# Row tiles for the w2_lo products of the 64 rest channels, and y_hi of these channels kept twice

**Profile.** One profiled execution on the slowest core, in us unless ns is written; L12 is line 12 of the kernel. 1 busy time (PEld: TensorE's weight loads), 2 busy tenths in 40 slices (PEclk: granted clock), 3 DMA queues, 4 the chain that ended last, 5 costly groups with the idle time before them and its releaser, 6 DMA issues.

```text
span 282.5 us, 4393 instructions; the slowest of 8 cores (278.7 to 282.5 us)
## 1 busy us (share of the span) xinstructions
PE 271.2 (96%) x1562; PEld 243.3 (86%) x1562; DVE 231.2 (82%) x409; ACT 133.6 (47%) x250; POOL 56.2 (20%) x74
## 2 busy tenths in 40 slices
PE   7889999999989899999899999999999999999994
PEld 5679999999989887888889899999889888888882
DVE  2689999999887688889797979996668888888873
ACT  4567677777654683224354528674117622222200
POOL 0014333687425100000121203343200000000000
PEclk9999999999999999999999999999999999999999
DMA  6999999999994401788999999699794176666667
GB/s 160 310 337 268 318 279 231 255 341 213 277 239 115 81 0 56 265 184 290 298 254 338 290 303 321 209 237 229 147 271 165 66 257 224 226 222 229 225 223 227
DMA packets 50981, 64.85 MB, mean 230 GB/s; under 512 B 10768, under 2 KB 46224, under 8 KB 50960
## 3 DMA queue, kind: packets, MB, share of 16 engines
q1 hardware_dynamic: 42256, 58.29, 71.0%
q10 hardware_dynamic: 8704, 6.29, 7.9%
HBM read 33.12 MB, written 31.46 MB: 229 GB/s over the span
## 4 chain that ended last, share of the span: by engine, by line
PE 62%; DMA 18%; DVE 11%; SPq 2%; ACT 2%; issue 2%; POOL 1%; ACTq 0%; DVEq 0%
PE ps_h L335 13%; DMA x<-xt_dram 9%; PE ps_o L377 8%; PE ps_o L395 6%; PE ps_o L403 6%; PE ps_o L396 6%; PE ps_o L404 6%; PE ps_o L411 6%; DMA out_dram<-x 6%; PE ps_h L336 6%; DVE xlo L573 4%; DVE hid_lo L594 2%; DVE x L639 2%; DMA cols_rest<-rows 2%; PE ps_f L348 2%
## 5 line engine op out<-in xcount | busy, mean ns | idle before, releaser
L335 PE MATMUL ps_h<-w1s,xhi 128*128 128x384 f32 x384 | 111.9, 359 | 1.3 <-DVE xlo L647 0.9
L336 PE MATMUL ps_h<-w1s,xlo 128*128 128x192 f32 x384 | 96.1, 250 | 0.0
L639 DVE SCALAR_TENSOR_TENSOR x<-ps_o,b_cols,x 128x512 f32<-128x512 f32 x96 | 69.1, 746 | 17.5 <-PE ps_o L411 17.4
L335 PEld LDWEIGHTS ps_h<-w1s,xhi 128*128 128x128 f32 x384 | 72.2, 188 | 3.9 <-DVE w1s L645 2.0
L336 PEld LDWEIGHTS ps_h<-w1s,xlo 128*128 128x128 f32 x384 | 73.3, 191 | 0.1
L573 DVE TENSOR_TENSOR xlo<-x,xhi 128x768 fp32r<-128x768 f32 (+1 forms) x65 | 63.1, 974 | 7.0 <-ACT xhi L453 6.8
L453 ACT ACTIVATE xhi<-x 128x768 fp32r<-128x768 f32 (+1 forms) x65 | 52.4, 815 | 26.2 <-DMA x<-xt_dram 16.9
L701 POOL TENSOR_TENSOR diff<-hid 128x192 f32<-128x192 f32 x30 | 21.3, 711 | 119.0 <-ACT hid L461 118.9
L395 PE MATMUL ps_o<-y_rest,w_hi 128*128 128x512 f32 x96 | 38.4, 400 | 0.3 <-DVE x L639 0.3
L403 PE MATMUL ps_o<-y_hi,w_hi 128*128 128x512 f32 x96 | 38.1, 397 | 0.0
L404 PE MATMUL ps_o<-y_hi,w_lo 128*128 128x512 f32 x96 | 38.1, 396 | 0.0
(11 more groups left out here) (46 smaller groups left out, 267.2 us busy)
## 6 DMA issues: line engine op xcount, KB each, us to landing
x<-xt_dram SPq DMA_DIRECT2D x30, 768.0 KB, 8.8
out_dram<-x SPq DMA_DIRECT2D x30, 768.0 KB, 5.4
rows<-filt ACTq DMA_DIRECT2D x32, 192.0 KB, 6.8
cols<-rows SPq DMA_DIRECT2D x16, 256.0 KB, 6.7
cols_rest<-rows SPq DMA_DIRECT2D x16, 128.0 KB, 7.0
out_dram<-x SPq DMA_DIRECT2D x6, 256.0 KB, 3.0
x<-xt_dram SPq DMA_DIRECT2D x3, 384.0 KB, 7.9
x<-w1t_dram SPq DMA_DIRECT2D x2, 288.0 KB, 4.1
```

Source lines behind the costliest of these rows:

```text
L335: nc.tensor.matmul(h[:, 0:2 * D], hi, w1s[:, k, :], start=k == 0, stop=False)
L336: ins = nc.tensor.matmul(h[:, D:2 * D], lo, w1s[:, k, 0:D], start=False, stop=k == KC - 1)
L639: nc.vector.scalar_tensor_tensor(x_unit, ps_o[u % O_BANKS][:].rearrange("p (t n) -> p t n", t=GTILES), b2_cols[:, k:k + 1], x_unit, ALU.ad ...
```

**Starting point.**

| what | before |
|---|---|
| median of three runs (lowest to highest) | 284.36 us (284.09 to 286.2) |
| the profiled execution's own time | 284.37 us |
| its span, slowest core (all cores) | 282.5 us (278.7 to 282.5) |
| TensorE busy (PE) / weight loads (PEld) | 96% / 86% |
| VectorE busy (DVE) | 82% |
| ScalarE busy (ACT) | 47% |
| GpSimd busy (POOL) | 20% |
| granted TensorE clock, mean of any core | 0.998 to 1.000 |
| TensorE's waits, all that the profile names | 7.2 us |

**Computes.**

```python
xs = jnp.einsum('bhwc,dc->bhwd', x, W1) + b1      # 768 -> 192 channels
xs = jax.nn.gelu(xs, approximate=False)
xs = fft_low(xs)       # abs of the real part of a 2-D low pass over h and w (64 x 64)
xs = jnp.einsum('bhwd,cd->bhwc', xs, W2) + b2     # 192 -> 768 channels
return x + xs
```

**Change tried.** In each unit the full matmul by w2_lo over the rest channels is dropped. In its place two units (k and k + 1) have their w2_lo products of the rest channels issued one behind the other: unit k on the rows 0 to 63 of TensorE's array, unit k + 1 on the rows 64 to 127, each with 64 contraction rows, 128 output channels and 512 columns, into two PSUM banks. Both need y_hi of the rest channels in their own half of the partitions, so ScalarE writes a new tensor, y_twice, with four activations of 64 x 256 for each group. The product w2_lo x y_lo of the rest channels is no longer computed. The units of a group are issued in pairs. For the first group the order is written out. On GpSimd the corner sum is accumulated in two steps straight into corner_acc, without the tensor diff.

```diff
+        y_twice = sb("y_twice", [P, 2, GTILES, WW // 2, 2, RW], F32R)
...
                 nc.tensor.matmul(o[:], w2_hi[:, 1, c], both, start=True, stop=False)
-                nc.tensor.matmul(o[:], w2_lo[:, 1, c], both, start=False, stop=False)
+
+            def rest_lo_products(b, k):
+
+                if k == 0:
+                    pe.wait_ge(s_ytwice, b + 1)
+                for n in range(2):
+                    own = slice(n * DR, (n + 1) * DR)
+                    o, c = ps_o[(KC * b + k + n) % O_BANKS], slice((k + n) * P, (k + n + 1) * P)
+                    hi = y_twice[own, b % 2, :, :, :, :].rearrange("p t w v n -> p (t w v n)")
+                    nc.tensor.matmul(o[:], w2_lo[own, 1, c], hi, start=False, stop=False, tile_position=(n * DR, 0))
...
-                    early = BLOCKS_FIRST if n == 0 else ()
-                    for k in early:
+                    first = blocks[0]
+                    if n == 0:
+                        for k in BLOCKS_FIRST:
+                            rest_products(n, k)
+                        for k in BLOCKS_FIRST:
+                            hi_products(n, k)
+                        rest_products(n, 1)
+                        rest_lo_products(n, 0)
+                        rest_lo_products(n, 2)
+                        hi_products(n, 1)
+                        first = HALF + 1
+                        for k in range(first):
+                            lo_product(n, k)
+                    for k in range(first, blocks[1], 2):
                         rest_products(n, k)
-                    for k in early:
-                        hi_products(n, k)
-                    for k in range(*blocks):
-                        if k not in early:
-                            rest_products(n, k)
-                            hi_products(n, k)
-                        lo_product(n, k)
+                        rest_products(n, k + 1)
+                        rest_lo_products(n, k)
+                        for u in range(k, k + 2):
+                            hi_products(n, u)
+                            lo_product(n, u)
...
+            def double_rest(b):
+                for v in range(2):
+                    for n in range(2):
+                        own, half = slice(v * DR, (v + 1) * DR), slice(n * DR, (n + 1) * DR)
+                        ins = nc.scalar.activation(y_twice[half, b % 2, :, :, v, :], y_of(cols_rest, b % GROUPS)[own], ACT.Abs)
+                ins.then_inc(s_ytwice, 1)
+
...
             def split_y(b):
                 split_rest(b)
+                double_rest(b)
...
                         if m == REST_BANKS + 0:
                             split_rest(GROUPS * n)
+                        if m == REST_BANKS + 1:
+                            double_rest(GROUPS * n)
...
-                    nc.gpsimd.tensor_tensor(diff[:], hid[:, a % 2, 0, :], hid[:, a % 2, 1, :], ALU.subtract).then_inc(s_diff, 1)
-                    pool.wait_ge(s_diff, a - i)
-                    nc.gpsimd.tensor_tensor(corner_acc[:, 0:D], corner_acc[:, 0:D], diff[:], ALU.add).then_inc(s_acc, 1)
+                    nc.gpsimd.tensor_tensor(corner_acc[:, 0:D], corner_acc[:, 0:D], hid[:, a % 2, 0, :], ALU.add).then_inc(s_half, 1)
+                    pool.wait_ge(s_half, a - i)
+                    nc.gpsimd.tensor_tensor(corner_acc[:, 0:D], corner_acc[:, 0:D], hid[:, a % 2, 1, :], ALU.subtract).then_inc(s_acc, 1)
```

More of the change, by code:

```diff
@@ L132, in lowpass_kernel @@
         filt = sb("filt", [P, FILT_SLOTS, 2, D])
-        diff = sb("diff", [P, D])
         corner_acc = sb("corner_acc", [P, D + DR])
@@ L183, in lowpass_kernel @@
         s_cols_rest = [sem(f"cols_rest_loaded{c}") for c in range(len(CHUNKS))]
-        s_diff = sem("corner_diff")
+        s_half = sem("corner_acc_first_tile")
         s_acc = sem("corner_acc_done")
@@ L194, in lowpass_kernel @@
         s_yrest_hi = sem("y_rest_hi_ready")
+        s_ytwice = sem("y_rest_hi_twice_ready")
         s_yrest = sem("y_rest_ready")
@@ L543, in _ @@
                         split_rest(REST_IN_A[n])
+                        double_rest(REST_IN_A[n])
                     if n in MAIN_IN_A:
```

**Effect.** The kernel now needs 4.4% more time.

The change made the kernel slower. It took 298.08 us (median of six runs) against 285.44 us for the kernel before, measured beside it (median of six, 284.09 to 287.65). Every ratio here leaves out runs over 1.5% above the fastest of their kernel or with one half of the cores behind at a lower clock, of the changed kernel's six the one in which four cores stood at a mean granted clock of 0.82 to 0.88; the other five took 297.01 to 298.91 us. The ratio is 1.0435 with a 95% interval of 1.0394 to 1.0476, about 12.4 us.

What follows compares the result with a forecast made beforehand. The prediction took TensorE to bound the last layer, busy all 7.00 us of a 7 us window. Its terms, -9.4 + 0.7 + 0.3 + 1.0 = -7.4 us, gave 277.0 us, range 272.5 to 288 us.

Steps and rivals of the forecast that it cites:

- The two tiles stream together and pay 0.235 us: Last layer, TensorE: a pair of half-height matmuls costs about 0.235 us for 0.47 us before, at most 11.3 us saved.
- 0.04 us a pair for the second tile's weights and the change between shapes: Last layer, TensorE: some 0.04 us a pair taken off the saving of at most 11.3 us, leaving -9.4 us.
- The expected 9.4 us gain: Last layer, TensorE: 48 pairs of half-height matmuls replace 96 full w2_lo matmuls over the rest channels, -9.4 us.
- The rival, in which each change empties the array: Each full-array/row-tile change costs 0.16 us, twice a pair: 0.555 us a pair, 290.5 us; chance 1 in 4.
- ScalarE's four activations cost 0.7 us in the first image's stage Y and 0.3 us in the second's: Stage Y: activations, 1.66 us a group, stand ahead of y_hi; first image loses 0.7 us, second 0.3 us.
- VectorE tight, and x reloaded too late, 1 us, called a guess: Last layer: VectorE's 5.8 us a group is tight, second image's reloaded x waits for its stores; 1 us lost.
- the forecast 6.4: Last layer: a group was to take about 6.4 us after the change, with VectorE's 5.8 us in it.

**Why the prediction was wrong.**

The main cause of the outcome is the cost of changing the array's shape. TensorE steps from one full 512-column matmul to the next every 0.235 us, in the kernel before and after. The change issues 48 pairs of row tiles and, but for two pairs in a row in the first group, puts full matmuls between one pair and the next. In the last stage a pair took 0.61 us and the two full matmuls that it replaces 0.47 us. With full-height matmuls put back over the same doubled operand and all else kept, the time from stage Y to the last matmul fell from 195.4 to 188.7 us; the kernel before takes 184.4 us there. So 6.7 of the 11.0 us lost on cores at full clock are the tiles' own. The forecast was a gain of 7.4 us and the outcome a loss of about 12.4 us; some 16 of these 20 us lie in the term of the second item below.

- *The two tiles stream together and pay 0.235 us.* Right. With every pair of tiles issued twice, two units took 2.74 us for 2.49, 0.24 us for a whole second pair.
- *0.04 us a pair for the second tile's weights and the change between shapes.* This is the step that failed: no row stood behind the 0.04 us, and the term was undersized almost ten times. It measured 0.38 us: 0.10 us more than a step going in, 0.19 us more on the pair and 0.10 us more after the first full matmul behind it. The weight loads show a part of it. In a stream of full matmuls each begins one matmul early; at both changes it begins only with the matmul that needs it, after 0.37 and 0.24 us without a load. But a late load alone, at a place of the kernel before without a change of shape, cost 0.08 us, and that behind its matmul. The expected 9.4 us gain turned into a loss of 6.7 us.
- *The rival, in which each change empties the array.* It took 0.16 us twice a pair. Its sum, 0.555 us a pair, came close to the 0.61 us, though its total of 290.5 us was still too low, and it should have had more than 1 chance in 4: a row of the profile showed a matmul's record outlasting its step by 0.16 us, and no row showed that a change of shape hides it. The Trainium skill, "TensorEngine Tiling (Array Packing)", section Key Properties, has both halves: changing the tiling mode drains the engine, and different tiles can load weights and multiply in parallel. This trace agrees with both, by the longer steps (0.33 us for 0.235) and late weight loads at each change and by the 0.24 us of a second pair. How the 0.38 us divides between the emptying and the weight load behind it was not tested by a run. From the 0.08 us of a late load alone, an estimate is 2 x 0.08 = 0.16 us for the two late loads and some 0.22 us for the rest.
- *ScalarE's four activations cost 0.7 us in the first image's stage Y and 0.3 us in the second's.* By themselves, in the kernel before, they cost 0.6 us at the first group and nothing in the second stage Y (10.6 us in both). Two things were missed. In stage A of the second image they stand ahead of a split of x, where VectorE waited 1.32 us and the stage took 33.8 us for 32.4. And in the new order of the first group TensorE reaches y_hi sooner and then needs an add that stands behind VectorE's splits: waits of 1.0 and 1.8 us for one of 0.3. With full-height matmuls in place of the tiles, the order and the activations so made the first four groups of the last layer 3.0 us longer, not 0.7.
- *VectorE tight, and x reloaded too late, 1 us, called a guess.* It did not show. VectorE's busy time in a 7 us window fell from 5.74 to 5.45 us, and the two steps of stage A behind the first four groups took 7.9 us for 8.0. But three pairs took 7.5 us and not the forecast 6.4, so the case that was feared never arose.
- *The clock* was not in the sum. Behind the pauses of the first group the granted clock stood at 0.50 for a while on five of eight cores, which cost four of them 1.5 us and one 2.9 us. With VectorE's split put behind one more add, the 1.8 us wait fell to 0.2 us, no core had the half clock there, and the kernel took 295.1 us for 298.1, of which 1.2 us are the shorter wait itself.

Together: 6.7 us for the tiles, 1.4 us in stage A, 3.0 us at the first group and 1.5 us of clock are 12.6 us, where the ratio gives 12.4 (11.2 to 13.6); the last term is that of most affected cores and not of each run's slowest, so that the sum comes so close is in part luck. The clock's fall goes with the pauses: three kernels with the 1.8 us wait had it on 13 of 24 profiled cores, two with the wait cut to 0.2 us on none of 16, and the kernel before on none of 8. On three more cores of the profiled kernels it fell earlier, within the first stage Y. Why it struck some cores and not others with the same pauses stays open.

**What to carry to other kernels.**

Count how often an instruction stream changes the array's shape, not how many matmuls are halved. Here a round trip cost 0.38 us and a pair of tiles saved one step of 0.235 us, so one pair between changes loses 0.14 us; by the same numbers two pairs between changes save about 0.09 us together, and at the one place of this kernel with two pairs in a row it was 0.06 us (1.34 us for 1.40). It takes more to be worth an operand kept twice; a kernel that gathers more pairs was not run. And operations put into an idle engine's queue still delay what stands behind them: look at what the next instruction in that queue releases, in every stage where they are added, and not only at the engine's busy share.

**What the runs showed of the hardware.**

Two 64-row tiles on the two halves of the array ran at the pace of one full matmul: 0.24 us for a further pair of 512 columns. The weight load of the first tile and that of the first full matmul behind the tiles did not start before the matmul they serve, where in a stream of one shape a load starts 0.235 us early. A load that waited 0.25 us for y_hi, with no change of shape, cost 0.08 us. TensorE was counted as busy for all of that time, 7.00 of 7 us, though two units took 6% longer; the step between starts and the busy share of the weight loads (5.65 and 4.46 us) were what showed it.
